# Joint stage of a transformer kernel: positions ahead of the first large matmul piece, all exponentials ahead of the gelus

### Which function is being tuned?

```python
h = concat([tok_ref(x), txt_ref(x_txt)], axis=1)          # 32 items x 159 tokens x 192
h = h + attn_ref(layernorm(h), ...)
h = h + ffn_ref(layernorm(h), ...)
# attn_ref, 12 heads of 64
q, k, v = grouped_proj(query, Wq) * SCALE, grouped_proj(query, Wk, bk), grouped_proj(query, Wv, bv)
score = (q + r_w_bias * SCALE) @ k.T + rel_shift((q + r_r_bias * SCALE) @ r_head.T)
out = layernorm(query + (softmax(score) @ v) @ Wo + bo)
# ffn_ref
out = gelu(x @ in_weight.T + in_bias, exact) @ out_weight.T   # 192 -> 768 -> 192
```

### What does the change do?

The arithmetic stays the same; the order of the work in a step changes on four engines.

- TensorE: the turn of new rows, the last values and the first two position pairs stand ahead of the first `up` or `down` piece; the second piece stands behind the other positions and the turns back, and the third behind the transposes.
- ScalarE: six exponentials (not nine) precede the copies of the keys; all fifteen precede the first gelu; the second and third gelu pairs stand further back; a one-element exponential ends each step that has gelus.
- VectorE: the reciprocal of item `u-1` moves from the end of its own step into the next, behind the first sums with positions; the copies of the transposed weights stand ahead of the residuals and change their order.
- GpSimd: the normalisation of an item's weights is cut into three pieces by heads, then the rest, each with a signal of its own.

```diff
--- before.py
+++ after.py
@@ -659,30 +660,32 @@
                 need(pool, hb_j, k, 1)
                 nc.gpsimd.tensor_tensor(h, h, hc[0:m, k % RH, :], ALU.add).then_inc(h2_ok.sem, 1)
 
+            def normalise(n, hh):
+                p = n % 2
+                need(pool, rd_ok, n, 1)
+                e = ej[:, p, 4 * hh:4 * hh + 4, 0:128]
+                nc.gpsimd.tensor_tensor(e, e, rd[:, p, 4 * hh:4 * hh + 4].unsqueeze(2).broadcast_to([128, 4, 128]), ALU.mult
+                                        ).then_inc(pn_ok.sem, 1)
+
             def normalise_left(n):
                 p = n % 2
-                need(pool, rd_ok, n, 1)
                 e = ej[:, p, NH:NH + 3, :]
                 nc.gpsimd.tensor_tensor(e, e, rd[:, p, NH:NH + 3].unsqueeze(2).broadcast_to([128, 3, 160]), ALU.mult).then_inc(pn_ok.sem, 1)
                 need(pool, ptj_ps, n - 2, 5)
                 nc.gpsimd.tensor_tensor(pk[:, p, :, :], ej[:, p, 0:NH, 128:160], rd[:, p, 0:NH].unsqueeze(2).broadcast_to([128, NH, 32]),
                                         ALU.mult).then_inc(pn_ok.sem, 1)
 
-            def normalise_main(n):
-                p = n % 2
-                need(pool, rd_ok, n, 1)
-                e = ej[:, p, 0:NH, 0:128]
-                nc.gpsimd.tensor_tensor(e, e, rd[:, p, 0:NH].unsqueeze(2).broadcast_to([128, NH, 128]), ALU.mult).then_inc(pn_ok.sem, 1)
-
             for u in steps:
                 for k in jobs(WO_AT, u - 1):
                     attention_norm(k)
                 if is_item(u - 1):
-                    normalise_left(u - 1)
+                    normalise(u - 1, 0)
                 for k in jobs(BACK_AT, u):
                     inverse_root(rs4, mv4, rows_of(k), k, EPS, mv4_ok, ve4_ok, rs4_ok, x4_ok)
                 if is_item(u - 1):
-                    normalise_main(u - 1)
+                    normalise(u - 1, 1)
+                    normalise(u - 1, 2)
+                    normalise_left(u - 1)
                 for k in jobs(FRONT_AT, u + 1):
                     m = rows_of(k)
                     inverse_root(rsx, mvx, m, k, EPS, mvx_ok, vex_ok, rsx_ok, xq_ok)
@@ -839,14 +842,13 @@
                                      ACT.Identity).then_inc(pt_act.sem, 1)
 
             for u in steps:
-                hidden = hidden_job(u)
+                hidden, front, back = hidden_job(u), jobs(FRONT_AT, u), jobs(BACK_AT, u)
                 if is_item(u):
                     need(act, rd_ok, u - 2, 1)
                     need(act, sl_sb, u, 3)
                     exponents(u, range(NH, NH + 3))
-                    for g in range(2):
-                        need(act, sm_sb, u, 3 * g + 3)
-                        exponents(u, range(g, NH, 4))
+                    need(act, sm_sb, u, 3)
+                    exponents(u, range(0, NH, 4))
                 if is_item(u + 1):
                     need(act, sl_ps, u, 1)
                     need(act, sm_ps, u, 4)
@@ -855,20 +857,18 @@
                         nc.scalar.activation(tk[:, p, :, :], bank[6 + p][:, 0:3 * S].rearrange("p (h k) -> p h k", h=3),
                                              ACT.Identity).then_inc(tk_ok.sem, 1)
                 if is_item(u):
-                    for g in range(2, 4):
-                        need(act, sm_sb, u, 3 * g + 3)
-                        exponents(u, range(g, NH, 4))
-                front = jobs(FRONT_AT, u)
-                back = jobs(BACK_AT, u)
+                    need(act, sm_sb, u, 6)
+                    exponents(u, range(1, NH, 4))
                 for k in front[0:1]:
                     turned(k)
-                if hidden:
-                    gelus(hidden[0], 3 * hidden[1])
                 if is_item(u + 2):
                     copy_positions(u + 2, 1)
                     copy_positions(u + 2, 3)
+                if is_item(u):
+                    need(act, sm_sb, u, 12)
+                    exponents(u, [k for k in range(NH) if k % 4 >= 2])
                 if hidden:
-                    gelus(hidden[0], 3 * hidden[1] + 1)
+                    gelus(hidden[0], 3 * hidden[1])
                 if is_item(u + 2):
                     copy_positions(u + 2, 5)
                     copy_positions(u + 2, 7)
@@ -879,14 +879,20 @@
                 for k in back[1:2]:
                     turned_back(k, bank[4])
                 if hidden:
-                    gelus(hidden[0], 3 * hidden[1] + 2)
+                    gelus(hidden[0], 3 * hidden[1] + 1)
                 if is_item(u - 1):
                     weights_t(u - 1, 0)
                     weights_t(u - 1, 2)
+                if hidden:
+                    gelus(hidden[0], 3 * hidden[1] + 2)
+                if is_item(u - 1):
                     need(act, pvj_ps, u - 1, 1)
                     need(act, wo_ps, JTL * ((u - 1) // JG - 1), (first_of(u - 1) + S - 1) // 128 + 1)
                     nc.scalar.activation(at[:, :, first_of(u - 1):first_of(u - 1) + S],
                                          bank[5][:, 0:3 * S].rearrange("p (h q) -> p h q", h=3), ACT.Identity).then_inc(at_ok.sem, 1)
+                if hidden:
+                    k = 6 * hidden[0] + 3 * hidden[1]
+                    nc.scalar.activation(primer_j[:, k:k + 1], cst[0:1, 0:1], ACT.Exp)
 
 
         @block.tensor
@@ -1223,6 +1229,10 @@
                 free5(n - 1)
                 for p in range(2):
                     mm(bank[5][:, p * HALF:(p + 1) * HALF], x[:, p, first:first + 128], wv[:, p, :], start=True, stop=True)
+
+            def last_values(n):
+                x = xT[:, (n // JG) % 2, :, :]
+                first = first_of(n)
                 for g in range(4):
                     rows = group_rows(g)
                     last = mm(bank[5][32 * g:32 * g + 32, D:D + 48], x[rows, g // 2, first + 128:first + 160],
@@ -1261,8 +1271,8 @@
 
             def transposes(n, u):
                 p = n % 2
-                need(pe, pn_ok, n, 3)
                 for hh in range(3):
+                    need(pe, pn_ok, n, hh + 1)
                     if is_item(u + 2):
                         if hh == 1:
                             need(pe, pos_act, u + 2, 3)
@@ -1275,11 +1285,13 @@
                     for g in range(4):
                         last = nc.tensor.transpose(bank[hh][:, 128 * g:128 * g + 128], ej[:, p, 4 * hh + g, 0:128], ident)
                     last.then_inc(ptj_ps.sem, 1)
+                need(pe, pn_ok, n, 4)
                 if is_item(u + 2):
                     need(pe, pos_act, u + 2, 4)
                 for hh in range(3):
                     last = nc.tensor.transpose(bank[3][:, 128 * hh:128 * hh + 128], ej[:, p, NH + hh, 0:128], ident)
                 last.then_inc(ptj_ps.sem, 1)
+                need(pe, pn_ok, n, 5)
                 free4(u)
                 for hh in range(3):
                     last = nc.tensor.transpose(bank[4][:, 128 * hh:128 * hh + 128],
@@ -1289,11 +1301,9 @@
             def weighted(n, u):
                 free5(u)
                 need(pe, vv_ok, done(u + 1), 2)
-                need(pe, pt_dve, n, 1)
+                need(pe, pt_dve, n, 2)
                 for hh in range(3):
-                    if hh == 1:
-                        need(pe, pt_dve, n, 2)
-                    else:
+                    if hh != 1:
                         need(pe, pt_act, n, 1 + hh // 2)
                     for g in range(4):
                         mm(bank[5][32 * g:32 * g + 32, hh * S:(hh + 1) * S], vj[:, n % 3, 3 * g + hh, :], pt[:, hh, g, 0:S],
@@ -1356,18 +1366,12 @@
                 if is_item(u + 1):
                     keys(u + 1)
                     values(u + 1)
-                if hidden:
-                    free67(u + 1)
-                    up(hidden[0], 3 * hidden[1])
-                    hiddens += 1
-                for k in down[0:1]:
-                    free67(u + 1)
-                    down_tile(k, bank[6])
-                    downs += 1
                 for k in front[0:1]:
                     free4(u)
                     turn(k)
                     fronts += 1
+                if is_item(u + 1):
+                    last_values(u + 1)
                 if is_item(u + 2):
                     n = u + 2
                     need(pe, xt_ok, JTL * (n // JG), (first_of(n) + S - 1) // 128 + 1)
@@ -1381,11 +1385,12 @@
                         need(pe, sm_sb, u, 12)
                     position_pair(n, 1)
                 if hidden:
-                    need(pe, gj_ok, hiddens, 0)
-                    up(hidden[0], 3 * hidden[1] + 1)
+                    free67(u + 1)
+                    up(hidden[0], 3 * hidden[1])
                     hiddens += 1
-                for k in down[1:2]:
-                    down_tile(k, bank[7])
+                for k in down[0:1]:
+                    free67(u + 1)
+                    down_tile(k, bank[6])
                     downs += 1
                 if is_item(u + 2):
                     need(pe, pos_dve, n, 1)
@@ -1410,11 +1415,20 @@
```

(58 more changed lines are left out.)

### What did one profiled run look like?

One profiled execution on the slowest core, in us unless ns is written; L12 is line 12 of the kernel. 1 busy time (PEld: TensorE's weight loads), 2 busy tenths in 40 slices (PEclk: granted clock), 3 DMA queues, 4 the chain that ended last, 5 costly groups with the idle time before them and its releaser, 6 DMA issues.

```text
span 2180.9 us, 65402 instructions
## 1 busy us (share of the span) xinstructions
PE 1943.0 (89%) x24910; PEld 1446.5 (66%) x24910; DVE 1527.8 (70%) x3818; ACT 1348.0 (62%) x2988; POOL 1293.1 (59%) x1682
## 2 busy tenths in 40 slices
PE   5899999999999999999999986888888888888867
PEld 3677777777777777777777774555555555555545
DVE  3798888898889888888888754565545454555441
ACT  1477777777777777777777603546555565555541
POOL 4787777777777777777777742334433344333241
PEclk8799999999999999999999987889999999999999
DMA  6000001000010001000000034654444454444410
GB/s 208 11 8 2 2 2 50 2 3 2 3 50 2 3 2 50 2 2 3 2 10 9 11 105 123 166 132 131 109 114 127 112 133 109 109 109 124 117 29 16
DMA packets 100914, 125.61 MB, mean 58 GB/s; under 512 B 8397, under 2 KB 88539, under 8 KB 96209
## 3 DMA queue, kind: packets, MB, share of 16 engines
q1 hardware_dynamic: 99406, 118.96, 20.0%
q0 software_dynamic: 1200, 2.46, 0.4%
HBM read 66.88 MB, written 54.51 MB: 56 GB/s over the span
## 4 chain that ended last, share of the span: by engine, by line
PE 54%; DVE 19%; issue 13%; ACT 10%; DMA 2%; POOL 2%; SPq 1%; DVEq 0%; ACTq 0%; POOLq 0%
PE bank L1007 8%; ACT ej L799 5%; PE bank L1084 5%; PE bank L1341 4%; DVE rden L1542 3%; PE bank L919 3%; PE bank L1087 3%; DVE rden L1541 3%; PE bank L1330 3%; PE bank L1244 2%; PE bank L966 2%; PE bank L1276 2%; PE bank L1349 2%; PE bank L1258 2%; PE bank L929 2%
## 5 line engine op out<-in xcount | busy, mean ns | idle before, releaser
L554 POOL TENSOR_TENSOR sc<-sc,ext 77x924 f32<-77x924 f32 x160 | 316.9, 1981 | 57.8 <-DVE sc L1476 56.2
L758 ACT ACTIVATE pT<-bank 77x462 f32<-77x462 f32 x320 | 159.0, 545 | 186.2 <-PE bank L929 185.2
L1476 DVE TENSOR_TENSOR sc<-bank,cst 77x924 f32<-77x924 f32 x160 | 178.0, 1113 | 79.6 <-PE bank L919 79.3
L799 ACT ACTIVATE ej<-ej,mn 128x159 f32<-128x159 f32 x480 | 197.9, 415 | 48.4 <-DVE mn L1626 48.3
L1007 PE MATMUL bank<-wc,gel 128*128 128x192 f32 (+1 forms) x1200 | 216.2, 330 | 5.4 <-DVE k_last L1533 3.3
L1007 PEld LDWEIGHTS bank<-wc,gel 128*128 128x128 f32 (+1 forms) x1200 | 196.5, 187 | 14.8 <-issue 10.4
L559 POOL TENSOR_TENSOR sc<-sc,mx 77x924 f32<-77x924 f32 x80 | 138.5, 1732 | 82.9 <-DVE mx L1481 82.9
L1657 DVE COPY pos_out<-bank 128x380 f32<-128x380 f32 x128 | 69.5, 551 | 155.2 <-PE bank L1244 141.9
L1481 DVE TENSOR_REDUCE mx<-sc 77x12 f32<-77x924 f32 x160 | 175.8, 1099 | 0.5 <-POOL sc L554 0.4
L929 PEld LDWEIGHTS bank<-cst,sc 77*77 77x77 f32 x1920 | 158.5, 151 | 22.5 <-issue 12.4
L929 PE MATMUL bank<-cst,sc 77*77 77x77 f32 x1920 | 162.5, 235 | 9.8 <-DVE sc L1476 9.6
(11 more groups left out here) (187 smaller groups left out, 5411.6 us busy)
## 6 DMA issues: line engine op xcount, KB each, us to landing
pos_scratch<-pos_out SPq DMA_DIRECT2D x128, 285.0 KB, 4.0
pos_in<-pos_scratch SPq DMA_DIRECT2D x32, 954.0 KB, 5.3
pos_scratch<-pos_out SPq DMA_DIRECT2D x128, 71.2 KB, 2.7
pos_in<-pos_scratch SPq DMA_DIRECT2D x32, 238.5 KB, 5.8
row<-in_rows SPq DMA_DIRECT2D x5, 672.0 KB, 5.2
pat<-in_patches SPq DMA_DIRECT2D x21, 153.0 KB
hc<-h_in SPq DMA_DIRECT2D x32, 96.0 KB
out<-yj SPq DMA_DIRECT2D x32, 96.0 KB
```

The lines of the kernel that those rows point to most:

```text
L554: nc.gpsimd.tensor_tensor(sc[:, k, :, :], sc[:, k, :, :], e.broadcast_to([TXT, NH, TXT]), ALU.add).then_inc(biased.sem, 1)
L758: nc.scalar.activation(pT[:, 6 * half:6 * half + 6, :].rearrange("p h k -> p (h k)"), bank[half][0:TXT, 0:6 * TXT], ACT.Identity).then_inc ...
L799: nc.scalar.activation(e, e, ACT.Exp, bias=mn[:, p, k:k + 1], scale=-1.0, accum_out=dn[:, p, k:k + 1]).then_inc(ex_ok.sem, 1)
L1476: V.tensor_tensor(dst, src, msk, ALU.mult).then_inc(masked.sem, 1)
```

### How long did it take before?

| | before |
|---|---|
| median of 3 runs | 2182.22 us (2176.54 to 2182.96) |
| profiled execution, time and span | 2183.11 us, 2180.9 us |
| joint stage | from about 1260 us to the end |
| starts of the content scores two steps apart | 1667.18 us and 1719.31 us |
| busy in 1660 to 1760 us: TensorE, ScalarE, VectorE, GpSimd | 84.95, 56.70, 51.06, 38.87 of 100 us |
| granted TensorE clock in 1660 to 1760 us | 0.97 |

### What did the forecast say?

TensorE was taken as the bound, its in-order queue stopping wherever ScalarE is late. Per four steps, 13.7 us saved less 4 to 5 of new waits leaves about 9; times eight, 72 us: 2182 becomes 2110 us, range 2082 to 2150.

### Did it help?

The kernel now needs 4.1% less time.

The changed kernel takes 2090.24 us, median of 4 runs (2088.13 to 2091.61), against 2179.84 us before in the same job: a ratio of 0.9587, 95% interval 0.957 to 0.9604, or 89.6 us less. The profiled execution has a span of 2089.7 us against 2180.9 us.

The account below looks back on a forecast made before the run.

Parts of the forecast that it names:

- TensorE's in-order queue bounds the stage, and what stops it is ScalarE: Where the change acts: TensorE is busy 85 us of 100, and its queue stops wherever ScalarE is late.
- The hole of odd steps closes, since turn and positions fill it and the copies come earlier: Odd steps, between values and down projection: turn and two position pairs fill the 2.9 us hole; copies follow six exponentials.
- The even steps gain 4 us by closed holes and lose 4 to 5 us by new ones: Even steps: the 1.6 us holes fill; new waits before the second up piece cost about 2 us in each hidden step.
- 3 us of low clock come back: Behind the odd step's hole, clock 0.50 for some 6 us: twelve passes take 4.20 instead of 2.22; about 3 us back.
- Four steps take about 104 us: The length taken for the four-step pattern over which the waits and savings were counted: about 104 us.
- The pattern is there eight times: Four steps repeated eight times: about 9 us gained in each, times eight 72 us.
- Each hole closes by the part aimed at it: Per four steps: 5.8 key copies, 3.0 clock, 3.2 key copies before up projections, about 1.7 of 2.1 copied weights.
- the 13.7 us counted per four steps: Sum of expected savings per four steps, 5.8 + 3.0 (clock) + 3.2 + about 1.7, before new waits of 4 to 5 us.
- the slower kernel that was feared: Hidden steps: gelus and late normalisation become one serial chain, 7 us lost in each of sixteen, about 2225 us; slower 0.06.

Follow-up runs that it names:

- the rest alone: Changed kernel with TensorE's front order and ScalarE's head start both put back, later pieces, gelus, reciprocal, normalisation and earlier copies kept: 2196.54 us, ratio 1.0071.

### Why was the prediction right, and where its sum was lucky?

The main cause: TensorE no longer runs dry in the odd steps that hold `down` tiles. Before, it stood still 2.9 us in each of these twelve steps until ScalarE had copied the keys, and behind some of these holes it then ran at half clock. They fall from 301.2 to 237.1 us, 64.1 of the 91 us between the two spans: TensorE idles 39.9 us less in them, and its busy time, for the same work, is 24.2 us shorter. In the middle of the stage it is now busy for 20.32 of 20.35 us of such a step. The first six steps, which have neither `up` pieces nor `down` tiles, give 21.5 us more, by another cause told below; the even steps with `up` pieces give 10.2 us; and the tail behind the last start takes 4.9 us more (86.8 to 91.7 us).

- *TensorE's in-order queue bounds the stage, and what stops it is ScalarE.* Right. With the gelus left out of the changed kernel, TensorE's work unchanged, the time fell from 2090.24 to 2061.13 us.
- *The hole of odd steps closes, since turn and positions fill it and the copies come earlier.* Right, and well sized: per four steps 6.7 us of idling (holes and half of the wait for copied weights) and 3.0 us of low clock were counted, and 6.7 and 4.0 were gained. The copies come 2.5 us earlier in such a step (8.1 to 5.6 us after its start); three exponentials fewer are half of it, and the other half, which the prediction left out, is the table load of 1.28 us that the one-element exponential takes into the step before. The two means are spares of each other there. With TensorE's front order put back alone (the first piece again ahead of the turn, the last values and two position pairs) the odd steps lost 5.1 us; with ScalarE's head start put back alone (nine exponentials again ahead of the key copies, no one-element exponential) they lost 14.5 us; with both, 54.6 us.
- *The even steps gain 4 us by closed holes and lose 4 to 5 us by new ones.* The sum was near: a steady pattern of four steps gained 0.8 us in them (50.31 to 49.52). That ScalarE comes too late, with no work left ahead of the second up piece, was right too, but not the reason given. All fifteen exponentials stood ahead of the first gelu in the kernel before as well (the last ended 9.2 us after the step's start, the gelu began at 11.1); what is new ahead of it are two position copies. And TensorE waits not for the gelu but for a turned copy (of rows that it has turned) queued behind it on ScalarE, 2.1 to 2.3 us.
- *3 us of low clock come back.* Half right. The granted clock of 0.50, 1.2 GHz, behind the odd step's hole is gone (the first down tile 4.20 to 2.21 us), but the clock now falls behind most holes of the even steps (0.66 in the 5 us from 1680 us on, where the first four passes of an up piece take 2.33 us; they take 1.24 where the clock holds). The mean of the whole execution barely moved, 0.962 to 0.966. On the clock, the Trainium skill's page "TensorE: Matmul & The Clock Gate", section "What's actually happening", says that the default state is throttled and activity releases it. The low clock here did follow idling, but in a kernel whose key copies were late again, a hole of the same 2.05 us was followed by full clock, so length alone does not tell.
- *Four steps take about 104 us.* Wrong: 100.44. The longer odd step of the pattern, 26.97 us, was counted twice; the other takes 23.16.
- *The pattern is there eight times.* Wrong, and this is where the sum was lucky. The holes that it counts stand in six patterns, 24 steps, and in one even step behind them. Eight times 9 us made the forecast gain of 72 us; the 24 steps gained 73.9 us, 12.3 us for each of six patterns. The first six steps were not in the sum. In three of them (odd, even, odd) TensorE waited 8.0 us in 57 us for position copies that stood behind all fifteen exponentials on ScalarE, and waits 2.4 us in 49 us now that two of these copies precede the last six. With the middle and late parts of the change alone, neither the front order nor the earlier key copies, the six steps gain 21.0 of their 21.5 us. The tail, not in the sum either, took 4.9 us back.
- *Each hole closes by the part aimed at it.* This step of the sum failed. TensorE's front order and ScalarE's head start, at which 12.0 of the 13.7 us counted per four steps were put, give only 43 us by themselves (2135.25 us): the position matmuls that fill one hole had covered another, and the second up piece then waits 2.95 us for its gelus. The rest of the change, alone, makes the kernel slightly slower (2196.54 us, ratio 1.0071); together they give 90 us. In the 24 steps alone the two parts gain 46.6 us, the rest loses 29.8, and all of it gains 73.9. By the order of the work the rest finds new cover: the remaining positions and the turns back ahead of the second piece, the transposes ahead of the third. No run splits it further. Of the slower kernel that was feared, a serial chain through ScalarE, GpSimd and TensorE, a part is real: in the rest alone the even steps take 410.9 us against 382.9, with waits of 4.0 us for the turned copy behind ScalarE's exponentials and gelus. TensorE has no wait for GpSimd there.

In even steps the positions in front serve ScalarE as much as TensorE. With the front order put back, ScalarE idled 1.30 and 0.49 us for turn and positions ahead of its last exponentials, and the holes for the turned copy grew from 2.1 and 2.3 to 3.6 and 4.0 us. The even steps lost 36.9 of the 44 us that this order is worth in the changed kernel, 21.5 us of it as idling and 15.4 us as longer busy time, with low clock behind the holes.

### What carries over to other kernels?

Work that is moved to fill one hole is taken from another: before pricing it, look at which wait it covers now, and move something else there. Where two engines feed each other in order, as here, the gains of reorderings need not add: two that aimed at the same wait were worth little more than one, and a part that helped in company cost time alone, so they are tried together and split afterwards. Count the steps that hold a hole before multiplying its price: here it was 12 odd steps, not 16. When a wait is closed, look at the step lengths by kind, here odd, even and first, not at the total.

### What was not expected of the hardware?

A table load of ScalarE costs its 1.28 us and hardly more here: the exponential before it ends at 1677.17 us (its sum is read out until 1677.27), the load starts at 1677.29 and the gelu at 1678.58, 1.41 us in all, and with the gelus left out the hole behind it shrank by 1.46 us. The Trainium skill's page "ScalarE: Activation LUTs", section "What ACT_TABLE_LOAD costs", gives about 1.28 us for the load, which agrees, and about 1.38 us for a drain besides, which this trace does not show.

The granted clock did not follow the length of the last hole alone. Behind 2.05 us of idling the first four passes of an up piece took 2.19 us in the changed kernel, whose odd steps are full, and 1.24 us in the kernel with nine exponentials ahead of the key copies again, whose odd steps have a hole of 1.1 us. Sixteen even steps were 10.3 us shorter there, with hardly other idling (44.2 against 43.2 us), which paid for most of the 14.5 us that the odd steps lost. Nor does the order of the work alone decide: in one even step of the changed kernel the clock held behind a hole of 2.32 us, the length behind which it is 0.66 at 1680 us.

```profile
1769.90 0.30 PE L1324 MATMUL bank<-cst,xq 128*128 128x128 f32 x1 [2.32 <-ACT x4T L819]
...
1770.15 1.24 PE L1340 MATMUL bank<-x4T,wfc 128*128 128x318 f32 x4
```

Why the fuller kernel loses the clock more often was not tried and stays open.
